# Queries and keys as row products, and transposes by DMA, in two attention stages of a fused two-block transformer

**Trace summary.** The page is one execution under the profiler, slowest core; times in us unless marked ns, Lnnn a source line. Parts: engine busy times, 40 slices in busy tenths (PEclk is TensorE's granted clock), DMA queues, the critical chain, the costliest instruction groups (busy, mean ns, idle before and its releaser), DMA issues. The chain is left out here.

```text
span 1057.3 us, 24743 instructions; the slowest of 8 cores (1051.8 to 1057.3 us)
## 1 busy us (share of the span) xinstructions
PE 956.1 (90%) x9594; PEld 644.3 (61%) x9659; DVE 719.7 (68%) x1515; ACT 617.3 (58%) x1396; POOL 348.8 (33%) x590
## 2 busy tenths in 40 slices
PE   5999985999999867999869999999999987999996
PEld 2454444766676523444347777777678756588884
DVE  5435435799889666767337898888888885566562
ACT  4234373677778637778646566666656633337663
POOL 2433433333244136668711112322232134332000
PEclk9999996899999988999989999999999996999999
DMA  8500900000000043424330000100000003505550
GB/s 263 182 2 9 309 1 1 2 2 2 2 2 2 2 115 97 65 56 80 67 100 2 2 2 2 42 2 2 2 2 3 2 1 88 163 17 179 181 176 24
DMA packets 48411, 59.59 MB, mean 56 GB/s; under 512 B 37083, under 2 KB 37339, under 8 KB 45480
## 3 DMA queue, kind: packets, MB, share of 16 engines
q1 hardware_dynamic: 47768, 57.99, 19.3%
q10 hardware_dynamic: 432, 0.01, 0.0%
q0 software_dynamic: 96, 0.01, 0.0%
HBM read 48.54 MB, written 1.05 MB: 47 GB/s over the span
## 5 line engine op out<-in xcount | busy, mean ns | idle before, releaser
L739 ACT ACTIVATE x_probs<-x_banks,x_ntop 128x77 f32<-128x77 f32 x256 | 79.0, 335 | 32.2 <-DVE x_ntop L621 32.2
L1357 PE MATMUL f_banks<-store_store,f_qhT 128*128 128x512 bf16 x250 | 57.4, 379 | 6.4 <-DMA f_qhT<-f_qh 4.6
L2539 DVE TENSOR_TENSOR store_store<-store_store 128x1024 bf16<-128x1024 f32 x30 | 37.2, 1241 | 27.9 <-ACT store_store L2617 27.8
L739 ACT ACTIVATION_READ_ACCUMULATOR x_probs<-x_banks,x_ntop 128x1 f32 x256 | 55.4, 216 | 0.0
L2121 PE MATMUL a_banks<-a_xh,store_wh 128*128 128x128 bf16 x512 | 50.7, 223 | 3.2 <-ACT a_v L1946 1.8
L412 PE MATMUL a_banks<-a_wh,a_xh 128*128 128x512 bf16 x186 | 50.0, 389 | 3.7 <-DVE a_wl L273 1.7
L1314 PE MATMUL f_banks<-store_first,f_qxT 128*128 128x512 bf16 x126 | 40.0, 399 | 14.7 <-ACT f_qxT L1243 10.6
L2869 PE MATMUL l_banks<-all_x,store_store 128*128 128x256 bf16 x384 | 48.4, 277 | 4.2 <-DVE all_x L2595 3.2
L412 PE MATMUL a_banks<-a_wh,a_xl 128*128 128x512 bf16 x191 | 50.8, 390 | 0.0
L2121 PE MATMUL a_banks<-a_xl,store_wh 128*128 128x128 bf16 x512 | 50.5, 222 | 0.0
L2121 PE MATMUL a_banks<-a_xh,store_wl 128*128 128x128 bf16 x512 | 50.3, 222 | 0.0
(11 more groups left out here) (441 smaller groups left out, 2808.8 us busy)
## 6 DMA issues: line engine op xcount, KB each, us to landing
store_store<-in_w_f SPq DMA_DIRECT2D x32, 512.0 KB, 4.4
store_store<-in_w_f SPq DMA_DIRECT2D x8, 1024.0 KB, 14.7
all_x<-in_x SPq DMA_DIRECT2D x16, 256.0 KB, 2.7
store_store<-in_w_x SPq DMA_DIRECT2D x4, 1024.0 KB, 9.5
store_store<-in_w_a SPq DMA_DIRECT2D x4, 512.0 KB, 9.8
store_store<-in_w_a SPq DMA_DIRECT2D x4, 256.0 KB, 6.2
store_store<-in_w_x0q SPq DMA_DIRECT2D x1, 1024.0 KB, 11.2
store_store<-in_w_x0k SPq DMA_DIRECT2D x1, 1024.0 KB, 14.0
```

The lines of the kernel that those rows point to most:

```text
L739: e = nc.scalar.activation(probs[:, p, h], psS(j)[:, n], ACT.Exp, bias=ntop[:, p, h:h + 1], accum_out=total[:, p, h:h + 1])
L1357: mm = nc.tensor.matmul(psY, qhT[:, p, c, :], ffn.down(c), start=c == 0, stop=c == FC - 1)
L2539: nc.vector.tensor_tensor(wl[:, r].rearrange("p w c t -> p (w c t)"), raw[:, r], wh[:, r].rearrange("p w c t -> p (w c t)"), ALU.subtract) ...
```

**Old kernel.**

| What | Value |
|---|---|
| Time, median of three runs | 1059.04 us (1058.84 to 1059.33) |
| Profiled execution, its own time | 1059.42 us |
| Its span on the slowest core | 1057.3 us |
| TensorE, VectorE, ScalarE, GpSimd busy | 956.1, 719.7, 617.3, 348.8 us |
| Granted clock of TensorE, mean of that core | 0.959 |
| Cross attention, first to last product of a turned `xn` | 170.1 to 351.1 us |
| Second attention, first to last product of a turned `xn` | 542.3 to 842.2 us |
| ScalarE, one activation of 128x512 out of PSUM (second attention) | 0.60 us |
| DMA engines busy from 700 to 780 us | 1% |

**Reference program.**

```python
# layer 0
x = x + Q_hat * global_feat                    # a product per token, known before the cross attention
x = x + cross_attention(layernorm(x), ctx)     # 16 heads of 32, 77 keys, softmax, W_o
x = x + ffn(...)                               # ternary weights, not touched
# layer 1
def infini_attention(x):                       # "second attention", 32 segments of 64 tokens
    q, k, v = proj(W_q), proj(W_k), proj(W_v)  # 16 heads of 32
    for each segment:
        sq, sk = elu(q) + 1, elu(k) + 1
        A_mem = (sq @ M) / (sum(sq * z) + EPS)
        A_dot = softmax(causal(q @ k.T / sqrt(32))) @ v
        a = beta * A_mem + (1 - beta) * A_dot
        M = M + sk.T @ (v - (sk @ M) / (sum(sk * z) + EPS));  z = z + sum(sk)
    return a @ W_o.T
x = x + infini_attention(layernorm(x))
x = x + context_attention(layernorm(x), ctx)   # needs a maximum of similarities over each row
x = x + gelu_experts(layernorm(x))
```

**Patch.** In the cross attention the tiles from the third on are no longer turned by TensorE. ScalarE and VectorE split `xn` as rows, into one buffer of 128x1024 bfloat16, and SyncE issues one DMA transpose of both halves. The addition of the moved values to `x` goes from VectorE to GpSimd.

In the second attention `xn` (from the third tile on), `a` (all but the last tile) and `new` (all but the last three) are split and turned in the same way. Queries and keys are now row products, 12 of 512 columns; ScalarE copies the row out of PSUM, and TensorE turns it with four float32 transposes. The two share one PSUM bank and one copy each, which take the room of the second score buffer. TensorE's list is reordered.

```diff
@@ cross attention
+        @block.sync
+        def _(sp):
+            for t in range(BY_PE, TB):
+                reached(sp, xl_ready, t)
+                freed(sp, qT_psum, t)
+                sp.dma_start_transpose(xT[:, t % 2], split[:].rearrange("p h n -> p (h n)")).then_inc(x_turned[t % 2], 16)
...
@@ GpSimd, move
                 nc.gpsimd.tensor_tensor(moved[:, t % 2], q_hat[:, t], gf[:], ALU.mult).then_inc(moved_ready, 1)
+                reached(pool, moved_ready, t)
+                nc.gpsimd.tensor_tensor(x[:, t], x[:, t], moved[:, t % 2], ALU.add).then_inc(x_moved, 1)
...
@@ VectorE, statistics and low half
-                reached(dve, moved_ready, t)
-                nc.vector.tensor_tensor(x[:, t], x[:, t], moved[:, p], ALU.add).then_inc(x_moved, 1)
                 reached(dve, x_moved, t)
-                carry_wait(nc, dve, consts)
...
+                    turned(dve, t - 1)
+                    nc.vector.tensor_tensor(split[:, 1], xn[:], split[:, 0], ALU.subtract).then_inc(xl_ready, 1)
...
@@ second attention
+            def turn_a(t, p):
+                if t < A_BY_DMA:
+                    reached(sp, al_ready, t)
+                    freed(sp, y_psum, t)
+                    sp.dma_start_transpose(aT[:, p], a_split[:].rearrange(flat)).then_inc(a_turned[p], 16)
+            def turn_xn(t, p):
+                if t >= XN_BY_PE:
+                    reached(sp, xl_ready, t)
+                    freed(sp, v_psum, t)
+                    sp.dma_start_transpose(xT[:, p], xn_split[:].rearrange(flat)).then_inc(xn_turned[p], 16)
+            def turn_new(t, p):
+                if t < NEW_BY_DMA:
+                    reached(sp, new_low, t)
+                    freed(sp, sim_psum, t, back=1)
+                    sp.dma_start_transpose(newT, new_split.rearrange(flat)).then_inc(new_turned[p], 16)
...
+            run_stages(sp, [(5, turn_a), (1, turn_xn), (6, turn_new), (5, load_w1)])
...
-                freed(dve, pT_psum, t, 2, 2)
-                nc.vector.tensor_tensor(score[:, p], masked, top[:, p].unsqueeze(2).to_broadcast([P, H, SEG]),
+                freed(dve, pT_psum, t, 2, 2, back=1)
+                nc.vector.tensor_tensor(score[:], masked, top[:, p].unsqueeze(2).to_broadcast([P, H, SEG]),
                                         ALU.subtract).then_inc(shifted, 1)
...
+            def keep_q_row(t, p):
+                reached(act, q_raw, t)
+                freed(act, q_psum, t, back=1)
+                nc.scalar.copy(q_row, psRaw).then_inc(q_raw_kept, 1)
...
-            run_stages(act, [(3, keep_sk), (5, high_a), (4, exponentials), (2, keep_q), (4, keep_pT), (1, high_xn),
-                             (6, new_normalise), (2, keep_k), (6, high_new), (2, keep_v), (0, normalise), (3, once(high_context)), (5, each(high_w2)),
+            run_stages(act, [(3, keep_sk), (4, exponentials), (2, keep_q_row), (5, high_a), (2, keep_q), (4, keep_pT),
+                             (1, high_xn), (6, new_normalise), (2, keep_k_row), (6, high_new), (2, keep_k), (2, keep_v),
+                             (0, normalise), (3, once(high_context)), (5, each(high_w2)),
...
+            def row_projection(bank, weight, t, p):
+                for n, (s, w) in enumerate([(xh, wh), (xl, wh), (xh, wl)]):
+                    for c in range(DC):
+                        mm = nc.tensor.matmul(bank, s[:, p, c, :], w[:, weight, c, :], start=n + c == 0,
+                                              stop=n == 2 and c == DC - 1)
+                return mm
...
             def queries(t, p):
                 reached(pe, xl_ready, t)
+                xn_by_dma(pe, t)
+                freed(pe, k_raw_kept, t, back=1)
+                row_projection(psRaw, WQ, t, p).then_inc(q_raw, 1)
+            def turn_queries(t, p):
+                reached(pe, q_raw_kept, t)
                 freed(pe, v_ready, t, back=1)
-                turned_projection(psA, WQ, t, p).then_inc(q_psum, 1)
+                for c in range(DC):
+                    mm = nc.tensor.transpose(psA[:, c * P:(c + 1) * P], q_row[:, c * P:(c + 1) * P], ident[:])
+                mm.then_inc(q_psum, 1)
...
-            run_stages(pe, [(5, once(common_row)), (3, turn_sk), (3, read_memory(0)), (5, turn_a), (2, queries),
-                            (4, finish(context_w1)), (4, turn_probs), (3, sum_update(0)),
-                            (1, turn_xn), (2, keys), (7, similarity), (4, attend), (3, read_memory(1)), (2, values),
-                            (6, turn_new), (5, out_projection), (3, sum_update(1)), (3, local_scores)], until=TB + 4)
+            run_stages(pe, [(3, turn_sk), (3, read_memory(0)), (5, once(common_row)), (2, queries),
+                            (4, finish(context_w1)), (7, similarity), (2, turn_queries), (4, turn_probs),
+                            (3, sum_update(0)), (1, turn_xn), (2, keys), (4, attend), (3, read_memory(1)),
+                            (2, turn_keys), (2, values), (6, turn_new), (5, out_projection), (3, sum_update(1)),
+                            (3, local_scores)], until=TB + 4)
```

More of the change, by code:

```diff
@@ L478, in l0_cross_attention @@
         moved = ph.sb("moved", [P, 2, D])
-        xn = ph.sb("xn", [P, 2, D])
-        xh = ph.sb("xh", [P, 2, DC, P], BF16)
-        xl = ph.sb("xl", [P, 2, DC, P], BF16)
+        xn = ph.sb("xn", [P, D])
+        split = ph.sb("split", [P, 2, D], BF16)
+        xT = ph.sb("xT", [P, 2, 2 * DC, P], BF16)
+        xh, xl = xT[:, :, 0:DC], xT[:, :, DC:2 * DC]
         qT = ph.sb("qT", [P, 2, DC, P])
@@ L521, in l0_cross_attention, with turned @@
          integers_ready) = (ph.sem(n) for n in names)
+        x_turned = [ph.sem(f"x_turned{p}") for p in range(2)]
         block = ctx.enter_context(nc.Block())
+        BY_PE = 2
+        def turned(eng, t):
+            if t >= BY_PE:
+                eng.wait_ge(x_turned[t % 2], (t - BY_PE) // 2 * 16 + 16)
         def early(stage):
@@ L603, in normalise @@
                 reached(dve, rstd_ready, t)
-                freed(dve, xnT_psum, t)
-                nc.vector.tensor_scalar(xn[:, p, :], x[:, t], mv[:, p, 0:1], rstd[:, p:p + 1],
+                if 1 <= t <= BY_PE:
+                    dve.wait_ge(xnT_psum, t)
+                freed(dve, xl_ready, t, back=1)
+                nc.vector.tensor_scalar(xn[:], x[:, t], mv[:, p, 0:1], rstd[:, p:p + 1],
                                         ALU.subtract, ALU.mult).then_inc(xn_ready, 1)
@@ L610, in low_xn @@
                 reached(dve, xh_ready, t)
[L611 to L613 removed]
+                if t < BY_PE:
+                    nc.vector.tensor_tensor(xl[:, p].rearrange(flat), psT, xh[:, p].rearrange(flat),
+                                            ALU.subtract).then_inc(xl_ready, 1)
+                else:
+                    turned(dve, t - 1)
+                    nc.vector.tensor_tensor(split[:, 1], xn[:], split[:, 0], ALU.subtract).then_inc(xl_ready, 1)
             def tops(chunks):
@@ L744, in high_xn @@
             def high_xn(t, p):
-                reached(act, xnT_psum, t)
-                freed(act, qT_psum, t)
-                nc.scalar.copy(xh[:, p].rearrange(flat), psT).then_inc(xh_ready, 1)
+                if t < BY_PE:
+                    reached(act, xnT_psum, t)
+                    nc.scalar.copy(xh[:, p].rearrange(flat), psT).then_inc(xh_ready, 1)
+                else:
+                    reached(act, xn_ready, t)
+                    turned(act, t - 1)
+                    nc.scalar.copy(split[:, 0], xn[:]).then_inc(xh_ready, 1)
             def keep_pT(chunks):
@@ L779, in turn_xn @@
             def turn_xn(t, p):
+                if t >= BY_PE:
+                    return
                 reached(pe, xn_ready, t)
@@ L783, in turn_xn @@
                 for c in range(DC):
-                    mm = nc.tensor.transpose(psT[:, c * P:(c + 1) * P], xn[:, p, c * P:(c + 1) * P], ident[:])
+                    mm = nc.tensor.transpose(psT[:, c * P:(c + 1) * P], xn[:, c * P:(c + 1) * P], ident[:])
                 mm.then_inc(xnT_psum, 1)
@@ L800, in queries @@
                 reached(pe, xl_ready, t)
+                turned(pe, t)
                 freed(pe, qT_ready, t, back=1)
@@ L1437, in l1_attention @@
         WQ, WK, WV, WO = range(4)
-        score = inf.room(0).rearrange("p (b n k) -> p b n k", b=2, n=H)
+        score = inf.room(0)[:, 0:2 * D].rearrange("p (n k) -> p n k", n=H)
+        q_row, k_row = (inf.room(0)[:, n * D:(n + 1) * D] for n in (2, 3))
         expo, relu = (inf.room(1)[:, n * 2 * D:(n + 1) * 2 * D].rearrange("p (w c s t) -> p w c s t", w=2, c=DC, s=2)
@@ L1443, in l1_attention @@
         sk = inf.room(2)[:, 2 * D:4 * D].rearrange("p (b n) -> p b n", b=2)
[L1444 to L1448, removed]
+        xn = ph.sb("xn", [P, D])
+        xn_split = ph.sb("xn_split", [P, 2, D], BF16)
+        xT = ph.sb("xT", [P, 2, 2 * DC, P], BF16)
+        xh, xl = xT[:, :, 0:DC], xT[:, :, DC:2 * DC]
+        a_split = ph.sb("a_split", [P, 2, D], BF16)
```

(166 more changed lines are left out.)

10 lines of the change are left out of this document (5 added, 5 removed).

**After the run.** The kernel needs nearly the same time, 0.46% more.

The changed kernel takes 1063.82 us (median of 6 runs) where the kernel before, run beside it, takes 1059.18 us. The ratio is 1.0046, with a 95% interval of 1.0025 to 1.0067: slower by 0.46%, about 5 us. The comparison leaves disturbed runs out. The profiled execution took 1063.39 us, its slowest core 1061.4 us.

A forecast was written before the change was run, and what follows sets the result against it. The prediction took TensorE to set the pace in both changed stages. From 1059 us it took 3 us for the second attention and 7 us for the cross attention: 1049 us, range 1038 to 1060, faster 0.80.

The forecast's parts named there:

- The cross attention gives 7 us: Cross attention: one set of turns goes, 0.44 us for 14 tiles, 6 us; 1.57 us addition leaves VectorE; net about -7 us.
- Three sets of turns go to the DMA, 0.44 us each a tile: Second attention: turns of xn, a, new go to DMA, two sets are added; net one set, 0.44 us, some 13 tiles: 6 us.
- the forecast's strongest counter-case: Second attention: DMA transposes take over 6 us, similarity and queries wait about 1 us a tile; about 1066 us; slower given 0.13.
- A row product takes as long as a turned projection, so the row form only adds two sets of turns: Second attention, queries and keys: both forms take 2.68 us; row form saves nothing itself and adds two sets of turns.
- The query row makes a wait of 0.2 to 0.3 us: Second attention: ScalarE copies the query row in 0.6 us behind only a 0.55 us similarity; 3 to 4 us in all.
- The key row has over 2 us of cover: Second attention: unlike the query row, the key row has over 2 us of cover, so no new wait was counted.
- The sum for the second attention: Second attention: 6 us gained from one set of turns less, against 3 to 4 us of query-row wait; net about -3 us.

**Why the prediction failed.**

The forecast was 1049 us, faster, in a range of 1038 to 1060; the kernel takes 1063.82 us and is slower. The main cause is the row form of queries and keys in the second attention: with the projections turned again, and all else of the change kept, the kernel took 1035.74 us, and the stage 330.17 instead of 361.32 us. The row form costs 31 us there; the rest of the change in that stage, above all the DMA transposes, gives 18.8 us (348.93 to 330.17), and the cross attention about 8 us. Of the 31 us, some 13 us are one wait that the forecast did not have at all: TensorE stood idle for 0.93 us a tile until ScalarE had emptied a PSUM bank.

- "The cross attention gives 7 us": right in size. Put alone into the kernel before, it gave a ratio of 0.9914, about 9 us, and the next stage began 7 us earlier. The way was less even than 0.44 us for each of 14 tiles. By the starts of the queries a tile fell from 12.05 to 10.87 us between 220 and 280 us, where TensorE also lost its idle time (busy for 79.43 of 80 us where it had been 76.14), and behind 300 us only from 11.47 to 11.38 us, but for the last one. The waits that went between 220 and 300 us had been put down mostly to ScalarE (2.0 us) and little to VectorE (0.6 us), so that the addition taken off VectorE ended them is not shown.
- "Three sets of turns go to the DMA, 0.44 us each a tile": right, but too small. That is 1.3 us a tile; with the projections turned, the tile was 1.83 us shorter than before (20.16 to 18.33). The transposes of 128 x 1024 bfloat16 landed in a median of 3.1 us, and the wait of the forecast's strongest counter-case, TensorE behind a transpose that takes over 6 us, is in none of the rows. The kernel came near the 1066 us of that case by another way. The forecast said that nothing in the trace before priced a DMA transpose; in fact its FFN stage issues 16 of them, of 128 x 2048 bfloat16 values, twice the size, and they landed in a median of 4.3 us:

```profile
f_qhT<-f_qh SPq DMA_TRANSPOSE x16, 4.3
```

- "A row product takes as long as a turned projection, so the row form only adds two sets of turns": right. Queries and keys took 2.59 and 2.69 us as row products, against 2.68 and 2.78 us turned, and two turns of 0.49 and 0.44 us come on top. The Trainium skill, "TensorE: Matmul & The Clock Gate", section "Wait — 56ns, not 53.3ns?", gives starts 55.6 ns apart for 128 columns and 215.7 ns for 512; by an estimate from that page 48 and 12 of them take 2.67 and 2.59 us, and the trace agrees (2.68 and 2.59 us). The wider moving operand saved only 0.09 us a projection here.
- "The query row makes a wait of 0.2 to 0.3 us": right, 0.19 or 0.29 us in each steady tile, 0.23 us on average.
- "The key row has over 2 us of cover": this is the step that failed. It is true of the way from the product to the turn, and no wait stands there. But the turn itself stood behind the second read of the memory, and ScalarE has 3.5 us of work behind it (exp and relu of the keys, then four copies, 2.37 us together) before the bank is free; the output projection writes into the same bank, and only the values lie between, 2.76 us (715.29 to 718.05). TensorE waited 0.93 us a tile. With the turn of the keys put one place earlier, ahead of that read, the wait was gone, a tile took 19.31 instead of 20.26 us, and the kernel 1051.33 us, a ratio to before of 0.9908 where the change has 1.0046.
- What the forecast left out at the ends of the stage. In the last tiles ScalarE's order was changed (exponentials ahead of the high half of `a`) and a similarity shared its bank with the last turned `a`. TensorE stood idle for 1.53 and 2.02 us, and on the slowest core its granted clock between 870 and 880 us was 0.83 where it had been 1.00: part of the last output projection ran at the lower level, 1.2 GHz, and took 4.27 instead of 2.60 us. With both waits removed the drain (from the last turn of `sk`, the keys of the memory, to the next stage) fell from 46.91 to 41.67 us and the kernel took 1059.92 us. In the first tiles nothing lies between a row product and its turn, and TensorE waits 0.7 us each time (0.68, 0.68, 0.78, 0.68 us in the first three iterations); from the first turn of `xn` to the sixth of `sk` the changed kernel takes 111.90 us, 107.33 before, and 102.28 with the turned projections.

The sum for the second attention was to be -3 us and came out as +12.4. By tile, from start to start of TensorE's work over nine tiles, the row form took 1.93 us (18.33 to 20.26): the wait ahead of the output projection 0.93, the two turns 0.93, the wait ahead of the turn of the queries 0.23, and small gaps beside these two waits 0.31; less 0.18 for the two shorter products, and less 0.29 ahead of the memory update, where TensorE no longer stood idle for VectorE (0.22 us a tile with the turned projections, none with the row form). The DMA transposes saved 1.83 us a tile, 0.5 us more than the three sets of turns: 0.10 of it is idle time ahead of the turn of `xn`, 0.16 a gap behind the turn of `sk`, and the rest lies in pieces of 0.1 us or less. The kernel with the turned projections still has 3.6 us of drain above the one before (44.87 against 41.23 us). The same two waits stand in its trace, 1.55 and 2.02 us, which would make up the 3.6 us; no run took them out there, so that is not shown.

**What to carry to other kernels.**

When an instruction moves in one engine's list, follow it to the last reader of what it writes, not to the next one: here the turn of the keys was in time for its own input, and late for the four copies that free its PSUM bank. Before changing the form of a product, count what it saves at the pace of the engine; here 48 products of 128 columns and 12 of 512 took the same time within 0.1 us, so a form that needs a copy and a turn afterwards only added. And when a change joins several parts, time them apart: of the three here, two gained 8 and 19 us and the third lost 31.

**What the runs showed of the hardware.**

A DMA transpose inside SBUF of 128 x 1024 bfloat16 values (256 KB) landed 3.1 us after its issue, median of 14, the same as the loads of 256 KB of `x` in the same trace (3.1 us; 2.7 us in the kernel before). The groups of DMA issues of the changed kernel (what, engine, operation, count, KB where known, median us to landing):

```profile
all_x<-in_x SPq DMA_DIRECT2D x16, 256.0 KB, 3.1
...
a_aT<-a_a_split SPq DMA_TRANSPOSE x15, 3.1
x_xT<-x_split SPq DMA_TRANSPOSE x14, 3.1
```

The Trainium skill, "Advanced Engine Details and Errata", section "X-Bar Transpose (TRN2)", says that such transposes are as fast as regular DMAs; the rows agree. Three of them a tile, beside the rest, kept the DMA engines busy for 28% of the time between 700 and 780 us. With the projections turned and the same three transposes the tile went down to 18.33 us, with VectorE busy for 76.34 and TensorE for 78.43 of 80 us.

The other thing is the price of short idle times ahead of dense work. With the keys turned one place earlier, TensorE stood idle for 1.53 and 2.02 us within 8 us on all eight cores. On two of them the granted clock fell behind these waits, the next output projection took 4.27 us instead of 2.59, and the drain of the stage 46.9 us; on the other six it did not fall there, and the drain was 44.7 to 44.8 us. So with the same two waits on every core the clock's share came on two only, and one core's trace does not tell whether it will.
